# Nine passes of the second convolution in every feature step, in place of six and twelve by turns

## The edit

The table of passes is written out by constants: how many passes are done by the end of each part. Passes by step, with the parts in brackets:

| step | before | after |
|---|---|---|
| 2 | 6 (0, 2, 2, 2) | 3 (0, 0, 1, 2) |
| 3 | 6 (0, 2, 2, 2) | 6 (2, 2, 1, 1) |
| 4, 6, 8, 10 | 12 (3, 3, 3, 3) | 9 (2, 2, 2, 3) |
| 5, 7, 9 | 6 (0, 2, 2, 2) | 9 (2, 2, 2, 3) |
| 11 | 6 (0, 2, 2, 2) | 12 (3, 3, 3, 3) |
| middle | 12 | 12 |

```diff
 def pass_table():
 
+    upto = {(2, 2): 1, (2, 3): 3, (3, 0): 5, (3, 1): 7, (3, 2): 8, (3, 3): 9}
+    for d in range(4, STEPS):
+        for part in range(PARTS):
+            upto[d, part] = 9 * (d - 3) + (2, 4, 6, 9)[part]
+    for part in range(PARTS):
+        upto[STEPS, part] = 75 + 3 * part
     table, done = {}, 0
     for d in range(STEPS + 1):
-        ready = TAPS * sum(last_window(u) // 2 + 2 <= d for u in range(UNITS))
         for part in range(PARTS):
-            upto = done + -(-(ready - done) // (PARTS - part)) if part or ready - done > TAPS else done
-            table[d, part] = [(k // TAPS, k % TAPS) for k in range(done, upto)]
-            done = upto
+            end = upto.get((d, part), done)
+            assert end <= TAPS * sum(last_window(u) // 2 + 2 + (part == 0) <= d for u in range(UNITS))
+            table[d, part] = [(k // TAPS, k % TAPS) for k in range(done, end)]
+            done = end
     rest = [(k // TAPS, k % TAPS) for k in range(done, UNITS * TAPS)]
     return table, rest
```

## The program it belongs to

```python
def _L1_conv_ref(x, W1, b1, Wred, bred, Wspan, bspan, W2, b2, Weca):
    f = mish(conv2d(xs, W1, b1))                     # xs: each channel by itself, 4 features
    top, bot = (f[:, :, :H2], f[:, :, H2:])
    ker = conv2d(jax.nn.relu(conv2d(bot, Wred, bred)), Wspan, bspan)
    top_inv = (patches * ker[:, None]).sum(axis=2)   # patches: 3x3 of top
    ...
    shuffled = jnp.concatenate([ti, jnp.roll(bo, -1, axis=1)], axis=3)
    out = mish(conv2d(shuffled, W2, b2))             # the second convolution
    pooled = out.mean(axis=(2, 3))
    ...
    return x * gate[:, :, None, None]

x = x + _L0_conv_ref(_gn(x), L0_conv_weight)
x = x + _L1_conv_ref(_gn(x), ...)
x = x + _L2_conv_ref(_gn(x), L2_conv_w, L2_conv_b)
x = x + _L3_conv_ref(_gn(x))
```

## Where the time went without the edit

| | |
|---|---|
| median of three runs | 5489.74 us (5481.26 to 5508.35) |
| profiled execution, its own time | 5480.58 us |
| its span in the profile | 5478.8 us |
| granted TensorE clock, mean | 0.923 |
| TensorE matmul busy | 4713.4 us (86%) |
| VectorE, ScalarE, GpSimd busy | 2480.6, 2060.8, 2529.9 us |
| chain that ended last | PE 60%, POOL 12%, ACT 10%, DVE 9% |

### Profiler output for the unedited kernel

The page is one execution under the profiler, slowest core; times in us unless marked ns, Lnnn a source line. Parts: engine busy times, 40 slices in busy tenths (PEclk is TensorE's granted clock), DMA queues, the critical chain, the costliest instruction groups (busy, mean ns, idle before and its releaser), DMA issues.

```text
span 5478.8 us, 174440 instructions
## 1 busy us (share of the span) xinstructions
PE 4713.4 (86%) x78352; PEld 1770.9 (32%) x78352; DVE 2480.6 (45%) x4434; ACT 2060.8 (38%) x2529; POOL 2529.9 (46%) x4106
## 2 busy tenths in 40 slices
PE   3988979899798997989989898897988979899894
PEld 1332323333233332333323333332333323333231
DVE  1236263452634526354363534626345273543725
ACT  2334344342433424343343433434334243433432
POOL 3517445173551726526164460735517265361741
PEclk8998989989899998999999899898999989999996
DMA  4636647365473645737367473664736557373651
GB/s 116 176 103 171 191 110 202 100 172 164 126 209 100 181 134 141 210 94 201 103 173 196 105 204 101 170 173 122 209 100 180 139 146 210 94 199 100 172 168 34
DMA packets 592615, 821.64 MB, mean 150 GB/s; under 512 B 146752, under 2 KB 477312, under 8 KB 591872
## 3 DMA queue, kind: packets, MB, share of 16 engines
q0 software_dynamic: 222720, 471.08, 31.7%
q1 hardware_dynamic: 369152, 339.40, 22.0%
HBM read 400.40 MB, written 134.78 MB: 98 GB/s over the span
## 4 chain that ended last, share of the span: by engine, by line
PE 60%; POOL 12%; ACT 10%; DVE 9%; issue 4%; SPq 3%; DMA 2%; POOLq 0%; ACTq 0%; DVEq 0%
PE psum L459 22%; PE psum L435 15%; PE psum L409 9%; PE psum L564 8%; POOL rt L333 6%; POOL acc L352 4%; PE psum L420 3%; ACT qt L646 3%; ACT xt L694 2%; SPq L298 2%; PE psum L573 2%; ACT fb L638 2%; DVE xt L889 2%; ACT ft L627 1%; POOL near_b L345 1%
## 5 line engine op out<-in xcount | busy, mean ns | idle before, releaser
L333 POOL DMA_DIRECT2D rt<-normalised x2688 | 1517.7, 573 | 394.3 <-DMA normalised<-hs 342.3
L459 PE MATMUL psum<-near_t,w 128*32 128x512 f32 x5760 | 1512.4, 627 | 53.4 <-issue 51.4
L459 PE MATMUL psum<-near_b,w 128*32 128x512 f32 x5664 | 1516.3, 629 | 0.0
L409 PE MATMUL psum<-rt,w 30*32 30x512 f32 x11264 | 1011.7, 601 | 258.9 <-issue 115.3
L435 PE MATMUL psum<-ft,wab 32*32 32x512 f32 x33792 | 1179.0, 587 | 43.8 <-ACT ft L627 29.7
L345 POOL DMA_DIRECT2D near_b<-fb x1056 | 579.9, 567 | 1303.4 <-PE psum L459 1104.5
L799 DVE TENSOR_TENSOR ti<-psum,qt 128x2048 f32<-128x2048 f32 (+1 forms) x176 | 385.5, 2190 | 1015.7 <-PE psum L435 907.5
L638 ACT ACTIVATE fb<-psum,bcol 128x1024 f32<-128x1024 f32 (+1 forms) x352 | 378.2, 1074 | 1108.9 <-PE psum L409 1108.9
L802 DVE TENSOR_TENSOR ti<-psum,ti 128x2048 f32<-128x2048 f32 (+1 forms) x176 | 386.0, 2193 | 903.9 <-PE psum L435 800.6
L435 PEld LDWEIGHTS psum<-ft,wab 32*32 32x32 f32 x33792 | 497.8, 104 | 729.9 <-issue 449.2
L627 ACT ACTIVATE ft<-psum,bcol 128x1024 f32<-128x1024 f32 (+1 forms) x352 | 377.4, 1072 | 833.7 <-PE psum L409 833.7
(11 more groups left out here) (123 smaller groups left out, 4040.0 us busy)
## 6 DMA issues: line engine op xcount, KB each, us to landing
rt<-normalised POOLq DMA_DIRECT2D x2688, 120.7 KB
near_b<-fb POOLq DMA_DIRECT2D x1056, 128.0 KB
near_t<-ti SPq DMA_DIRECT2D x1040, 128.0 KB
xt<-x_dram SPq DMA_DIRECT2D x512, 128.0 KB
normalised<-hs SPq DMA_DIRECT2D x496, 129.0 KB, 2.6
out_dram<-xt SPq DMA_DIRECT2D x496, 128.0 KB, 4.4
out_dram<-xt SPq DMA_DIRECT2D x16, 112.0 KB, 4.3
normalised<-hs SPq DMA_DIRECT2D x16, 96.8 KB, 2.3
```

Source lines behind the costliest of these rows:

```text
L333: pool.dma_start(rt[32 * g:32 * g + 30, 2 * (t % 2) + s % 2, half, 0:GROUPS * PAD - 2], bass.AP(src.tensor, src.offset, [[ROW_N, 10], [1, ...
L409: last = nc.tensor.matmul(psum[32 * g:32 * g + 32, a, 0:SIDE * n], w1[row:row + 30, kind, :], rt[row:row + 30, 2 * (t % 2):2 * (t % 2) + n ...
L459: last = nc.tensor.matmul(bank[rows:rows + 32, :], w2[:, kind, tap, :], ring[:, at:at + 2, dx:dx + SIDE], start=(k == 0), stop=(k == TAPS ...
```

## On the chip

New time over old: 1.0409, so slower.

| | before | nine passes a step |
|---|---|---|
| median | 5495.73 us (4 runs) | 5720.94 us (4 runs, 5713.88 to 5723.78) |
| ratio to before | | 1.0409, 95% interval 1.0379 to 1.0439: slower |
| span in the profile | 5478.8 us | 5717.0 us |
| mean granted clock | 0.923 | 0.91 |
| TensorE matmul busy, idle in the span | 4713.4 us, 765.4 us | 4792.1 us, 924.9 us |

The span grew by 238 us: TensorE idled 159.5 us longer, and the same 78,352 matmuls were busy 78.7 us longer. Where the idle time went is in the waits of TensorE after the change. The names: fb and ft are what ScalarE makes of conv1's sums for the lower and the upper half of the image; the reduction reads fb, the spans read ft; ti is what VectorE makes of the spans; acc is GpSimd's sum over the image before.

A forecast was written before the change was run, and what follows sets the result against it. TensorE was taken to bound the eleven feature steps of an image. The sum 5489.7 - 83 - 13 + 28 + 24 + 48 + 37 gave about 5530 us, leaned down to 5508; range 5435 to 5575.

The forecast's parts named there:

- The leaning to slower: Whole kernel: slower by over 0.5% given chance 0.39, against 0.31 for within 0.5% and 0.30 for faster.
- waits for ScalarE's fb: Next first convolution after six-pass steps 3, 5, 7, 9: two passes fill empty part 0, saving 1.3 us each, about -83 us.
- waits for ft behind a third pass in the last part of steps 5, 7 and 9: Part 3 of these steps: the third pass hides some small waits for ft, about -13 us.
- swap product's wait for GpSimd's acc: Step 2: two of three removed passes had covered this wait and now cost 16 x 1.7 = 28 us.
- thin parts of step 3: Single passes in parts 2 and 3 of step 3 give about 1.5 us too little cover: 24 us.
- late rt loads: the waits: Steps 6 and 8: near_b released about 15 us into the step before delays rt loads; 1.5 us stall each, 48 us.
- near_t wait of step 9, moved and grown: Step 9: transfer-set wait moves to the next product; the 2.3 us shortening of steps 7 and 8 returns there, 37 us.
- The way to the other side: Faster outcome: rt and near_t land in time, both transfer terms vanish, about 5445 us; faster by over 0.5% had chance 0.30.

## Looking back

### Why the prediction missed

**The outcome and its cause.** Nine passes a step took 5720.9 us against 5495.7, 4.1% more. The main cause is shown from both sides. A unit of the second convolution (conv2) now ends late in the odd step, and its end frees the slot for a near_b move, which went out 15.5 us into step 5 and not 0.4 us. GpSimd issues in order, so the sixteen rt loads of the next step stood behind it and landed too late: TensorE waited for them once in step 6 and once in step 8 of every image, 3.0 to 8.5 us, 5.0 on average, and its matmuls ran slower behind each wait. With the near_b moves that wait for a ring slot (the gated moves) put behind the rt loads and nothing else changed, the kernel took 5449.9 us, 271 us less; with six and twelve passes, and GpSimd's queue held back only ahead of the rt loads of steps 6 and 8, it took 5853.2 us, 360 us more than before.

**The range.** 5508 us was forecast, 5435 to 5575; 5720.9 us is far outside. The leaning to slower was right and its cause was among those named, but it stood in the sum with 48 us of a loss of 225. Term by term, over the profiled executions (5478.8 us before, 5717.0 after, so 238 us in all, where the sum had 41):

| term | put at, us | measured, us |
|---|---|---|
| waits for ScalarE's fb | -83 | -75 |
| waits for ft behind a third pass in the last part of steps 5, 7 and 9 | -13 | -13 |
| swap product's wait for GpSimd's acc | +28 | +32 |
| thin parts of step 3 | +24 | +24 |
| late rt loads: the waits | +48 | +172 |
| slower matmuls | not in the sum | +79 |
| near_t wait of step 9, moved and grown | +37 | -2 in step 9; +23 in other steps, 16 of it in step 4 |

The rows are rounded and leave small waits out, so they come to 240 and not to 238.

**That even parts remove the waits for ScalarE's fb: right.** The four steps named lost their 83 us in full; step 4, whose parts went from three passes to two, got 8 us more. With the gated moves behind the rt loads in both, nine a step was 81 us faster than six and twelve (5449.9 against 5530.8 us).

**That a third pass in the last part hides ft waits, and that two passes taken from ahead of the swap product and the thin parts of step 3 cost something: right.** (The swap product is the one that reads acc; ft is ScalarE's output for the upper half, which the spans read.) At the ends of steps 5, 7 and 9 the ft waits fell from 12.7 us to nothing. The wait for acc went from 16.4 to 48.0 us. Behind the single pass in the last part of step 3 the ft wait grew by 14.6 us, and the reduction of step 3 waited 9.7 us for ti.

**That the late rt loads would stall steps 6 and 8 by 1.5 us each, 48 us: the step that failed.** The mechanism was right, and nearly the moment of the release, "about 15 us into that step" (15.5 us). The size was not, in two parts. First, the wait. The sum let the loads begin 15 us into the step before, took 4.5 us to issue the first eight, and, with a stall of 1.5 us, left 5.0 us from there to the product. The means over the 16 images:

| us | in the sum | step 6 | step 8 |
|---|---|---|---|
| loads begin, into the step before | 15 | 17.2 | 16.2 |
| issuing of the first eight | 4.5 | 4.5 | 5.5 |
| from there to the product that reads them | 5.0 | 5.8 | 7.8 |
| TensorE was ready for it, into the step before | 23 | 23.4 | 23.6 |
| wait | 1.5 | 4.0 | 5.9 |

So the landing is a little under half of what was put too small, 0.8 and 2.8 us. The rest is time of GpSimd: the release came 0.6 us later than put, the move itself took 0.54 us to issue, and in every image there was a pause of 2.0 to 2.2 us, ahead of the loads of step 6 in one and within the first eight loads of step 8 in the next. The pause was there before the change too, where no engine waited behind it. The 32 waits hold 159 us, and 11 small ones in steps 9 and 10 another 12 us.

Second, the clock, which the sum had left out altogether. Around the stall of step 6 in the ninth image (3026.60 to 3031.41) the windows are (stretch, length; busy us of TensorE, its weight loads, VectorE, ScalarE, GpSimd; clock, DMA share, GB/s):

```profile
3023.00:3027.00 4.00, 3.60 (x100) 1.41 (x96) 0.36 (x1) 0.00 (x0) 4.00 (x8) 1.00 0.90 262
3027.00:3031.00 4.00, 0.00 (x0) 0.00 (x0) 1.93 (x1) 0.00 (x0) 4.00 (x9) 0.78 1.02 289
3031.00:3035.00 4.00, 3.59 (x26) 0.98 (x29) 0.00 (x0) 1.11 (x1) 1.06 (x2) 0.50 1.01 346
3035.00:3039.00 4.00, 4.00 (x48) 1.40 (x41) 0.00 (x0) 1.31 (x2) 0.08 (x1) 0.87 0.32 110
3039.00:3043.00 4.00, 4.00 (x113) 2.06 (x112) 0.18 (x1) 0.47 (x2) 4.00 (x8) 1.00 0.49 149
```

After 4.8 us without a matmul the granted clock was down from 1.00 (2.4 GHz) to 0.50 (1.2 GHz), and the first product behind the wait took 1.96 us where the like one five microseconds later took 1.09. Step 6 was busy 22.34 us for work that took 20.01 us in step 5: 2.3 us more. The Trainium skill, "TensorE: Matmul & The Clock Gate", section "What's actually happening", says that the throttled clock is the default and that activity lifts it; the trace agrees, with 0.50 right behind the idle stretch and 1.00 again from 3039 on.

Wait and clock together are the loss. Steps 6 and 8 took 26.7 and 28.7 us on average, and 20.0 us each in the kernel with the gated moves behind the loads. That is 6.7 and 8.7 us, in 16 images 247 us (159 of waits, 88 of slower matmuls), and the profiled executions of these two kernels differ by 249.5 us (5717.0 and 5467.5); what else changed between them nearly cancels.

**That the near_t wait of step 9 moves to the next product and grows by 37 us: it moved and did not grow.** In step 9 conv2's own wait for its rows fell from 49.8 to 2.6 us, and 45.3 us stand ahead of the spans instead. What the spans' wait for ti grew by beside that, the sum had not named: 15 us in step 4. VectorE itself waited 988.7 us for near_t, 91.7 before, while TensorE's wait ahead of the spans for VectorE's ti was 79.3 us in all. That is what spoke for near_t as the cause, and it fell: with the rt loads moved ahead and near_t untouched, TensorE still waits 75.6 us for this ti, and the kernel is faster than before.

**The way to the other side.** "rt and near_t land in time" was put at 5445 us. With rt in time and near_t as it is, it was 5449.9 us. That the two are so close is in part luck. In the profiled execution, which took 5469.3 us, the waits of conv2 and of the spans for these rows were together 17 us longer than before and the matmuls 13 us busier, and the sum had put both at nothing.

### What to carry to other kernels

When a schedule is smoothed, list what each engine's in-order queue holds behind a semaphore that now comes later, above all transfers that the next stage needs: a move that nobody is waiting for can hold one that everybody is. Put a transfer that waits on a ring slot behind the loads that wait on nothing, and spread the work evenly with it; here that pair turned 4.1% of loss into 0.75% of gain, while the order without the spreading cost 0.8%. When you price a late load, count from its release everything that the issuing engine still does, its pauses too. And price a wait of TensorE with the slow clock behind it: here, on 5.0 us of wait, 2.7 us of slower matmuls.

### What the runs showed of the hardware

- The time from the issue of the eighth rt load to the product that reads the eight was not the same everywhere. At the start of an image of the kernel before, 32 loads were issued from 2758.41 on, the eighth by about 2763.0, and TensorE's first product began at 2765.91: 2.9 us, at a DMA share of 0.83. In steps 6 and 8 of the changed kernel's ninth image it was 5.5 and 7.7 us, at a DMA share of 1.00 and 1.07. The 8.91 us of GpSimd's line are issuing alone. The Trainium skill, "Perfetto Trace Analysis", section "DMA Instruction — SWDGE (GPSIMD)", says that the reported end is when the descriptors have been written, not when the data has moved; the trace agrees, with the product of step 6 starting at 3031.41, 5.5 us after the eighth load's own end at 3025.95. "DMA: Bandwidth & Descriptors" of the Trainium skill, section "Issuing engines are not separate DMA queues", says that transfers of all issuing engines share the sixteen DMA engines and interleave; no run here separates that from other reasons for the longer landing.
- The slow clock cost about the same behind a short wait as behind a long one. Step 6 of the second image waited 3.0 us and was busy 22.98 us; step 8 of the fourteenth waited 8.5 us and was busy 22.92 us; without a wait, in the kernel with the gated moves behind the loads, both are busy 20.0 us.

```profile
579.62:605.61 25.99, 22.98 (x370) 7.67 (x367) 4.58 (x2) 6.98 (x7) 17.71 (x32) 0.87 0.86 234
4806.82:4838.23 31.41, 22.92 (x377) 8.33 (x373) 8.15 (x8) 6.99 (x7) 19.42 (x35) 0.84 0.83 195
```

- Not explained: a pause of GpSimd of 2.0 to 2.2 us between two of its transfers. Before and after the change alike it came three times in every two images, and at the same places of GpSimd's order of transfers, whatever the time: ahead of the loads of step 6 and within those of step 10 in one image, within those of step 8 in the next. Where the order was changed, the places changed too (2.02 us behind the first rt load of step 6, in the ninth image). The semaphores that these loads wait for had long been reached.
